# First stage of a convolution scan: order of the last normalised rows, and part of batch 8's mixing done ahead of the first step

**Trace summary.** One profiled execution on the slowest core, in us unless ns is written; L12 is line 12 of the kernel. 1 busy time (PEld: TensorE's weight loads), 2 busy tenths in 40 slices (PEclk: granted clock), 3 DMA queues, 4 the chain that ended last, 5 costly groups with the idle time before them and its releaser, 6 DMA issues.

```text
span 748.7 us, 18341 instructions
## 1 busy us (share of the span) xinstructions
PE 675.1 (90%) x5044; PEld 640.6 (86%) x5044; DVE 588.2 (79%) x1413; ACT 505.4 (68%) x917; POOL 438.1 (59%) x480
## 2 busy tenths in 40 slices
PE   1588888849999999999999999988999999999995
PEld 1377667738999989999899999988999999999995
DVE  7679999955989788886979798785766777777774
ACT  1188988895687767676676768675666666666661
POOL 1555776614576757565675757834555555555554
PEclk9999999977999999999999999997999999999998
DMA  9956655051555555545554543323444444444444
GB/s 181 172 122 142 145 128 127 16 112 24 105 108 98 90 107 108 103 86 102 107 108 83 105 81 55 53 43 57 72 71 72 75 72 74 73 71 70 70 77 78
DMA packets 412050, 68.18 MB, mean 91 GB/s; under 512 B 411988, under 2 KB 411988, under 8 KB 411988
## 3 DMA queue, kind: packets, MB, share of 16 engines
q1 hardware_dynamic: 359764, 61.17, 44.2%
q10 hardware_dynamic: 52224, 6.30, 5.4%
HBM read 33.85 MB, written 33.55 MB: 90 GB/s over the span
## 4 chain that ended last, share of the span: by engine, by line
PE 49%; DVE 19%; SPq 11%; issue 10%; ACT 6%; DMA 2%; POOL 1%; ACTq 1%; DVEq 1%; POOLq 0%
PE ps_conv L1118 26%; PE ps_conv L1122 13%; SPq L318 10%; PE ps_mix L1009 6%; DVE st L658 5%; DVE x_sb L752 3%; DVE st L766 3%; ACT x_paired L497 3%; PE ps_in L1023 2%; DVE carry L885 2%; DMA x_sb<-in_x_dram 2%; DVE carry_l L895 1%; DVE staged L872 1%; PE ps_small L999 1%; ACT rows L540 1%
## 5 line engine op out<-in xcount | busy, mean ns | idle before, releaser
L416 POOL TENSOR_TENSOR total<-x_paired,carry 128x256 f32<-128x256 f32 (+1 forms) x256 | 238.2, 931 | 222.9 <-DVE staged L872 215.2
L566 ACT ACTIVATE carry_h<-carry 128x256 fp32r<-128x256 f32 x252 | 105.3, 418 | 174.3 <-DVE carry L885 125.6
L1118 PE MATMUL ps_conv<-carry_h,wh 128*128 128x256 f32 x1260 | 202.1, 291 | 5.9 <-ACT carry_h L566 5.9
L540 ACT ACTIVATE rows<-x_paired,shift,rstd 128x256 f32 (+1 forms) x240 | 200.8, 843 | 0.2
L1122 PE MATMUL ps_conv<-carry_l,wh 128*128 128x256 f32 x1260 | 191.3, 282 | 0.8 <-DVE carry_l L895 0.8
L1118 PE MATMUL ps_conv<-carry_h,wl 128*128 128x256 f32 x1260 | 190.7, 282 | 0.0
L895 DVE TENSOR_TENSOR carry_l<-carry,carry_h 128x256 fp32r<-128x256 f32 x252 | 141.4, 561 | 57.7 <-ACT carry_h L566 42.4
L1118 PEld LDWEIGHTS ps_conv<-carry_h,wh 128*128 128x128 f32 x1260 | 168.5, 190 | 11.3 <-ACT carry_h L566 8.8
L1122 PEld LDWEIGHTS ps_conv<-carry_l,wh 128*128 128x128 f32 x1260 | 167.8, 189 | 1.3 <-DVE carry_l L895 1.0
L1118 PEld LDWEIGHTS ps_conv<-carry_h,wl 128*128 128x128 f32 x1260 | 168.3, 189 | 0.0
L380 POOL TENSOR_TENSOR xs<-x_sb,minus_rstd 128x512 f32<-128x512 f32 x104 | 140.3, 1364 | 35.2 <-DVE minus_rstd L734 23.3
(11 more groups left out here) (101 smaller groups left out, 358.6 us busy)
## 6 DMA issues: line engine op xcount, KB each, us to landing
x_sb<-in_x_dram SPq DMA_DIRECT2D x52, 512.0 KB, 4.1
out_dram<-staged SPq DMA_DIRECT2D x832, 32.0 KB, 1.6
rows<-in_x_dram SPq DMA_DIRECT2D x12, 512.0 KB, 4.0
out_dram<-staged ACTq DMA_DIRECT2D x192, 32.0 KB, 1.8
x_paired<-in_L_conv_W_dram SPq DMA_DIRECT2D x2, 80.0 KB, 2.8
x_paired<-in_L_conv_W_dram SPq DMA_DIRECT2D x2, 64.0 KB, 2.5
x_paired<-v_attention_centers_dram SPq DMA_DIRECT2D x1, 0.0 KB
x_paired<-v_attention_spreads_dram SPq DMA_DIRECT2D x1, 0.0 KB
```

The source lines that it names most:

```text
L416: ins = nc.gpsimd.tensor_tensor(summed[:, w0:w0 + n, :], x1_rows(wave, it, i, 1, s * WS + w0, n)[:, 0, :, :], carried[:, w0:w0 + n, :], AL ...
L540: nc.scalar.activation(rows[:, g % 2, :, w // WS, :, w % WS], x1_rows(wave, it, g * RG, RG, w, 1)[:, :, 0, :], ACT.Identity, scale=rstd2[: ...
L566: nc.scalar.activation(carry_h[s][:, EDGE:EDGE + J, :].rearrange("p j w -> p (j w)"), carry[s][:, :], ACT.Copy).then_inc(high_ready[s], 1)
L1118: nc.tensor.matmul(ps_conv[:, s * BANK:s * BANK + SW], w[:, d, :], carry_h[s][:, d:d + J, :].rearrange("p j w -> p (j w)"), start=(w is wh ...
```

**Timings so far.**

| what | value |
|---|---|
| median of 3 runs | 750.62 us (749.61 to 754.8) |
| the profiled execution: its time, its span | 750.49 us, 748.7 us |
| TensorE matmul busy | 675.1 us (90% of the span) |
| VectorE busy | 588.2 us (79%) |
| ScalarE busy | 505.4 us (68%) |
| GpSimd busy | 438.1 us (59%) |
| mean granted TensorE clock | 0.971 |
| TensorE in the chain that ended last | 49% of the span |

**Task.**

```python
def _gn(v, G=32, eps=1e-05):              # per batch, over rows, positions and a pair of channels
    g = v.reshape(B_, H_, W_, G, C_ // G)
    m = jnp.mean(g, axis=(1, 2, 4), keepdims=True)
    s = jnp.var(g, axis=(1, 2, 4), keepdims=True)
    return ((g - m) / jnp.sqrt(s + eps)).reshape(v.shape)

x = x + L0(_gn(x))   # L0: mixes the 128 positions by a softmax map, 4 maps by channel, plus a bias
x = x + L1(_gn(x))   # L1: scan over the 64 rows: new = row + relu(conv1d(carry, W)), 9 taps
```

**Modification.** ScalarE keeps batch 7's last chunk before it makes any first rows, and then makes those of batches 0 to 3; VectorE makes those of batches 4 to 7 inside its `finish`, between the steps of the statistics. Chunk 0 of batch 8 is mixed, added and turned in `finish`, and chunk 1 is scaled and mixed there; chunk 1's addition (`mix_to_x1`) moves to step 0 of the scan. Steps 0 to 3 of the first iteration no longer mix, step 2 no longer turns in chunk 0, and the additions of steps 1 and 3 are gone from there.

```diff
@@ -396,9 +396,9 @@
                     return
                 if i == 0 and prev:
                     scale_half(b, e, e, 0, 1)
-                if i % 2 == 1 and i < STEPS - 1:
+                if i % 2 == 1 and i < STEPS - 1 and (prev or i > 2):
                     scale_half(b, e, e, (i + 1) // 2, 0)
-                if i % 2 == 0 and i > 0:
+                if i % 2 == 0 and i > 0 and (prev or i > 2):
                     scale_half(b, e, e, i // 2, 1)
                 if i == 5 and prev:
                     rstd2_of(b - 1)
@@ -435,6 +435,8 @@
             for m in range(2):
                 scale_half(W, 0, 0, 0, m)
             rstd2_of(W - 2)
+            for m in range(2):
+                scale_half(W, 0, 0, 1, m)
             rstd2_of(W - 1)
             for e in range(2):
                 iteration(0, e, W + e, e, e > 0, True)
@@ -609,14 +611,13 @@
                     act.wait_ge(squares2_done, 2 * b)
                 keep_in(b, b % 2, 0, b, 2, 0, 4, None, sums2 if b < W - 1 else None)
 
-            for w in range(W - 2):
-                first_rows(0, w)
             keep_in(W - 1, 1, 0, W - 1, CH - 1, 0, 4, None)
             shift2_of(W - 2)
-            first_rows(0, W - 2)
+            for w in range(3):
+                first_rows(0, w)
             dev_c2_of(W - 1)
+            first_rows(0, 3)
             shift2_of(W - 1)
-            first_rows(0, W - 1)
             for e in range(2):
                 iteration(0, e, W + e, e, e > 0, True)
             with act.Fori(1, ITERS // 2 - 1) as pair:
@@ -832,8 +833,10 @@
                     moments2(b - 1)
                 if i in (4, 6) and gap % 2 == 1:
                     stats2(b, 1, bw, (i - 4) // 2, gap // 2)
-                if i % 2 == 1 and gap == 3:
+                if i % 2 == 1 and gap == 3 and (prev or i > 3):
                     mix_to_x1(b, e, i // 2, ps_mix)
+                if i == 0 and gap == 1 and not prev:
+                    mix_to_x1(b, e, 1, ps_mix)
                 if i == 3 and gap == 3 and prev:
                     deviations2(b - 1, 1)
                 if i == 4 and gap == 3 and prev:
@@ -856,12 +859,26 @@
                 if i == 1 and gap == 0 and prev:
                     keep_shift1(b, e)
 
-            def finish(b, wave):
-                for n in range(4, TU):
-                    stats2(b, wave, W - 1, n // 2, n % 2)
+            def first_row(w):
+
+                dve.wait_ge(shift2_ready, w + 1)
+                nc.vector.tensor_scalar(rows[:, 0, :, w // WS, :, w % WS], x1_rows(0, 0, 0, RG, w, 1)[:, :, 0, :],
+                                        rstd2[:, w:w + 1], shift2[:, w:w + 1],
+                                        ALU.mult, ALU.add).then_inc(rows_ready, 1)
+
+            def finish(b):
+                stats2(b, 0, b, 2, 0)
+                stats2(b, 0, b, 2, 1)
+                mix_to_x1(W, 0, 0, ps_mix)
+                stats2(b, 0, b, 3, 0)
+                stats2(b, 0, b, 3, 1)
                 moments2(b)
-                deviations2(b, wave)
-                variance2(b, wave)
+                first_row(4)
+                deviations2(b, 0)
+                first_row(5)
+                variance2(b, 0)
+                first_row(6)
+                first_row(7)
 
             def flip_out(wave, it, i, s):
 
@@ -957,7 +974,7 @@
             for b in range(W):
                 for c in range(CH):
                     alone_chunk(b, c)
-            finish(W - 1, 0)
+            finish(W - 1)
             for e in range(2):
                 iteration(0, e, W + e, e, e > 0, True)
             with dve.Fori(1, ITERS // 2 - 1) as pair:
@@ -1072,7 +1089,8 @@
                 if not more:
                     prep_last(b, e, i, after)
                 elif after == 1:
-                    mix_half(b, i // 2, i % 2, ps_mix, b * CH + i // 2)
+                    if prev or i > 3:
+                        mix_half(b, i // 2, i % 2, ps_mix, b * CH + i // 2)
                     if i == 0 and prev:
                         turn_in(b - 1, 1 - e, CH - 1)
                     if i == 6 and more:
@@ -1095,13 +1113,19 @@
 
                 if wave == 0:
                     turn_in(b, e, CH - 1)
+                    for m in range(2):
+                        mix_half(W, 0, m, ps_mix, W * CH)
                     pe.wait_ge(in_kept, W * CH - 1)
                 for s in range(NS):
                     clear(wave * H, s)
                 if wave == 0:
+                    for m in range(2):
+                        mix_half(W, 1, m, ps_mix, W * CH + 1)
                     pe.wait_ge(var2_ready, b)
                     mean2_of(b, wave)
                 var2_of(b, wave)
+                if wave == 0:
+                    turn_in(W, 0, 0)
 
             def clear(t, s):
 
```

**Effect.** New time over old: 0.991, so faster.

The changed kernel took 744.25 us (median of 16 runs, 740.48 to 749.7); the kernel before took 751.29 us beside it (16 runs, 748.85 to 755.3). The ratio is 0.991 with a 95% interval of 0.989 to 0.993: faster by 0.9%, or 6.8 us of 751.29 us (the two medians lie 7.0 us apart).

The account below looks back on a forecast made before the run. One chain between first stage and scan, for which every engine waits, was taken as the bound. Terms 3.6 (first carry) + 3.6 (steps after it) + 0.6 (clock) = 7.8 us gave 742.8 us, range 739.0 to 748.0 us.

Parts of the forecast that it names:

- the first rows leaving the path to the first carry: Between first stage and scan: ScalarE's 3.83 us of rows leave the path, about 0.2 us returns; first carry 3.6 us earlier.
- 3.6 us for batch 8's two mixings, one turning and one addition: Scan's first steps: this work, 3.86 us in all, leaves the chain; 3.6 us taken, as ScalarE's work then bounds sooner.
- the room for the moved work: Ahead of the scan: TensorE's moved work falls into 160.00 to 172.80 us, where it was busy 4.28 of 12.80 us.
- nothing of which is given back later: Whole scan: the full 7.8 us stays to the end, as the whole scan starts earlier.
- 0.6 us from a clock that is at half speed for less long: TensorE around the scan's start: clock granted less long at half speed (0.50 there, 0.86 next) brings 0.6 us more.
- The rival that the prediction named: Small chain before the scan: chunk 1's mixing at 0.50 clock adds some 4 us; no gain, 751.5 us; no own chance stated.
- The rival's other half: Scan's first steps: the lighter steps only wait for output stores; part of the 751.5 us case, no own chance stated.

**Why the prediction was right in its sum, and which of its steps failed.**

The main cause of the gain is the first rows leaving the path to the first carry. The prediction said that keeping batch 7's last chunk first takes ScalarE's 3.83 us of rows off the path, less 0.2 us. That held: from the end of chunk 2 to the first carry it took 8.95 us in place of 12.73 us, 3.78 us less. With the new order of the rows alone, and batch 8's work left where it was, that stretch took 8.66 us and the kernel 750.44 us against 754.45 us, 4.0 us less (ratio 0.9947, 0.9924 to 0.997). VectorE makes a row in 0.45 to 0.52 us, inside waits for TensorE and GpSimd; the chain had room for three of four. The fourth stands at its end in place of ScalarE's 0.84 us.

The prediction gave 3.6 us for batch 8's two mixings, one turning and one addition that leave steps 0 to 3. The mechanism held, and the size nearly so. In the first pair of profiles these steps took 19.86 us before and 17.69 us after, 2.2 us less, but the half clock reached 3.9 us into the scan before and 6.8 us after. At a like clock, half for 6.2 to 6.8 us, they took 20.9 us with the old work (the order of the rows alone; the kernel before with half of its early stores left out) and 17.5 to 17.7 us without it (batch 8's part alone; the changed kernel): 3.2 to 3.4 us less. TensorE had the room for the moved work in the stretch ahead of the scan, as was said, where it was busy 5.23 us of 7.90 us.

The step that failed is "nothing of which is given back later". Steps 4 to 11 took 42.8 and 42.3 us in two profiles of the changed kernel, where they took 40.3 us before. SyncE issues the output stores and the loads of the coming batches in one queue, and a store takes about 0.49 us from one issue to the next there (0.45 us of issue and the gap), eight of them 3.9 us a step. Batch 10's last chunk stands behind the stores of the rows; before, it was issued 1.73 us ahead of step 10's carry and came just in time, after, 0.92 us ahead of it, so VectorE waited 0.74 us for the load and then 0.88 us for a store to land. In the second profile it waited 0.8 us for a store at step 5 and 0.5 us for the load. With half of the early stores left out these waits were gone, steps 10 and 11 took as long as in the kernel before, and steps 4 to 11 took 41.0 us. So of the 2.0 to 2.5 us given back the queue takes 1.3 to 1.8 us. The other 0.7 us are lost in steps 4 to 6; 0.3 us of it lies in step 4, which took 5.5 us in every profile with batch 8's part and 5.2 us in every one without it, and why stays open.

Batch 8's part alone shows the loss most plainly: it gained 2.3 us in steps 0 to 3, lost 3.4 us in steps 4 to 11 and ended with nothing (ratio 0.9999). Whether it is worth its place on top of the order of the rows is less sure than the rest: both together took 0.991 of the time before, the order alone 0.9947, a difference of 2.8 us, and the intervals overlap. The traces speak for it: the order alone already loses 2.0 us in steps 4 to 11 and both parts lose 2.0 to 2.5 us, so most of the 3.2 to 3.4 us of the lighter steps stays.

The prediction's 0.6 us from a clock that is at half speed for less long is not borne out, nor refuted. In the changed kernel's first profile the half clock lasted 6.83 us, all of it inside steps 0 and 1, where it cost 1.7 us (9.26 us against 7.55 us in an execution at full clock). TensorE stood idle 1.91 us ahead of the first convolution in both executions; in the first the clock fell to 0.50 there, in the other it stayed at 1.00. So it is a matter of the single execution, and a pair of profiles can't show the term. Of the four profiles with both parts (one of them with half of the early stores left out, one with idle multiplications put into TensorE's gap) three had no half clock in these steps, while all four with one part or none had it for 3.9 to 6.6 us, and the mean granted clock over all runs on one chip rose from 0.971 (14 runs) to 0.981 (9 runs). That mean includes the stretch ahead of the scan, and no run sets the term apart. The Trainium skill, page "TensorE: Matmul & The Clock Gate", section "What's actually happening", says that a hardware block sets this clock by how busy TensorE has been recently. The traces agree in that the clock fell in the idle stretch, but with the same code and the same idle time it fell in one execution only.

The rival that the prediction named, chunk 1's mixing at half clock ahead of batch 7's mean, did not come about: TensorE did that mixing in 1.97 us at full clock and took up the mean 0.65 us after VectorE began the moments, where it took 0.52 us before. The whole of batch 8's part lengthens the stretch up to the first carry by 0.3 us (8.95 us against 8.66 us without it): its addition on VectorE puts the moments 0.84 us later, and from there to the first carry it takes 0.55 us less, with the clock at 0.92 and not 0.50 in that stretch. The rival's other half, that the lighter steps only wait for output stores, came about in part.

The forecast of 742.8 us came out 1.5 us too low, 0.7 us of it because the kernel before took 751.29 us and not the 750.62 us from which it was reckoned. The terms that the traces show come to 4.5 to 5.2 us: 3.8 us at the first carry and 3.2 to 3.4 us in steps 0 to 3, less 2.0 to 2.5 us in steps 4 to 11. Measured were 6.8 us. The missing 1.6 to 2.3 us no trace places; single executions differ by as much, and the clock may hold a part. So it is in part luck that a sum without the loss came within 1 us of the measured gain.

**What to carry to other kernels.**

Where several engines wait for a chain of small operations, look for large work standing in front of the chain on one engine's program order, and put it into the chain's own waits on whatever engine is idle there: it was worth 4.0 us of 754 us, by order alone. Work taken out of a loop's first steps is worth only what the next paced resource lets through: ask how early the queue of transfers issues the next load relative to the step that needs it; here the margin was under 2 us. Test two parts of one change by themselves: here the work moved ahead alone gave nothing, the order of the rows alone 4.0 us and both together 6.8 us.

**What the runs showed of the hardware.**

A store's issue on SyncE takes as good as the same time for half the bytes: 0.43 us for 16 KB and 0.45 us for 32 KB. Two of the 16 stores behind a 512 KB load take longer: in the changed kernel's trace the first 1.20 us and the third 2.08 us, in the kernel before the first 1.06 us and the seventh 1.62 us. The Trainium skill, page "DMA: Bandwidth & Descriptors", section "Issuing engines are not separate DMA queues", calls the sequencer's time to initiate a DMA "usually small relative to the DMA itself". Here it isn't: 0.49 us from issue to issue against 1.6 us to landing. With eight stores a row and one queue it is the issue that holds up the loads: in the changed kernel the queue issued without a gap from 176 us to 214 us. For this case the measurement decides.

A short stretch at half clock in the first stage moves everything behind it. It was at 36 to 41 us in the profile of the kernel before, and absent in the changed kernel's, well ahead of any changed instruction; first the window of before, then that of after (length; busy TensorE, its weight loads, VectorE, ScalarE, GpSimd; granted clock, DMA share, GB/s):

```profile
36.00:41.00 5.00, 4.83 (x22) 4.31 (x23) 1.41 (x4) 2.96 (x5) 0.00 (x0) 0.66 0.41 94
```

```profile
36.00:41.00 5.00, 4.64 (x31) 4.14 (x32) 2.96 (x5) 3.16 (x6) 1.33 (x2) 1.00 0.50 105
```

From there up to 122 us the additions of the first stage came 1.55 us earlier in the changed kernel's profile; 1.08 us of that are left when the rows begin. Why stays open. It stood there in four of the eight profiles taken: in the three of kernels without batch 8's part and in one of the five with it. A profile is a single execution, and a difference of 1 or 2 us between two of them is no evidence until the stretch in which it arises has been found.
